# Transposes of the identity that nobody reads, ahead of and between the products of a vision tower's last attention

## The diff under test

`keep_clock(n)` issues n transposes of the 128x128 identity into a corner of a PSUM bank, which nothing reads. Sixteen go ahead of the `proj` products, behind a wait for the copy of x2T, which reads that bank. For images 1 to 3, two go between the first scores and the sum of the image before, and two behind the second scores.

```diff
+SCORE_EXTRA, SUM_EXTRA = 2, 16
...
         fr = psum[:, 2:4, :]
         bk = psum[:, 4:8, :]
+        clock_ps = fr[:, 1, 384:512]
...
             def trig_end(c):
+                need(pe, f_act, FRONT_ACT, "x2Tb", min(c + 1, CHUNKS - 1) if isinstance(c, int) else c + 1)
+                keep_clock(SUM_EXTRA)
                 need(pe, t_act, TRIG_ACT, "csT", c)
                 for t in range(NT):
                     i = mm(acc_flat[0:TT, D * t:D * t + D], csT[:, TT * t:TT * t + TT], proj_w[:, :], start=True, stop=True)
...
+            def keep_clock(n):
+
+                for _ in range(n):
+                    tr(clock_ps, ident[:, :], ident[:, :])
+
             def back_end(c, trig_c, fill):
 
                 for i in range(IMGS):
                     scores(0, i, c)
+                    if i:
+                        keep_clock(SCORE_EXTRA)
                     if i:
                         weighted(i - 1, c, trig_c)
                     else:
                         fill(0)
                     scores(1, i, c)
                     if i == 0:
                         fill(1)
+                    else:
+                        keep_clock(SCORE_EXTRA)
                 weighted(IMGS - 1, c, trig_c)
```

## The program it belongs to

```python
h = concat(cls_tok, concat(cls, patches @ W + b) + pos_emb)        # 64 x 145 x 128
h = h + L0_attn(layernorm(h))   # one inner learning step per image, 8 heads of 16
h = h + L0_ffn(layernorm(h))    # silu(sum_n cos(x / w_n + b_n) @ pc + sum_n sin(...) @ ps), 64 angles
h = h + L1_attn(layernorm(h))   # one causal head of width 64, layer norm
h = h + L1_ffn(layernorm(h))    # the last attention, then a mixture of experts:
    scores = einsum('bqhd,bkhd->bhqk', q, k) / sqrt(16)            # 8 heads of 16
    attn = softmax(scores)
    o = einsum('bhqk,bkhd->bqhd', attn, v) @ Wo + bo
    t = layernorm(x + o) * ln1_g + ln1_b
    out = expert[argmax(t @ gate_W + gate_b)](t) * max(softmax(...))   # 8 experts, 128 -> 512 -> 128
```

## Baseline

| what | value |
|---|---|
| time, median of 3 runs | 3065.7 us (3063.1 to 3066.38) |
| the profiled execution's own time | 3060.95 us |
| span of the profile | 3059.2 us |
| PE (TensorE matmul) busy | 2235.1 us, 73% |
| DVE (VectorE) busy | 2028.9 us, 66% |
| ACT (ScalarE) busy | 1675.9 us, 55% |
| POOL (GpSimd) busy | 573.6 us, 19% |
| chain that ended last, by engine | PE 40%, DVE 21%, issue 13%, ACT 11% |
| L1455 in that chain | 5% |
| L1469 in that chain | 4% |
| mean granted TensorE clock | 0.796 of full |

### Profiler output for the unedited kernel

How to read it: one execution, slowest core, us unless ns; L and a number is a source line. 1 busy time by engine, 2 the same in 40 slices (tenths; PEclk the granted TensorE clock), 3 DMA queues, 4 the chain that set the end, 5 groups by cost and what they waited for, 6 DMA issues and landing times.

```text
span 3059.2 us, 56400 instructions
## 1 busy us (share of the span) xinstructions
PE 2235.1 (73%) x20869; PEld 1478.9 (48%) x20869; DVE 2028.9 (66%) x4750; ACT 1675.9 (55%) x1520; POOL 573.6 (19%) x499
## 2 busy tenths in 40 slices
PE   3678787877787878777777878787878767454776
PEld 3435454545454535454545444454545344334665
DVE  2487787776858585858585868686777865332443
ACT  0276566665656575656574747565666656111332
POOL 0011030302121111212121212030303020103333
PEclk6687887878888787979787878787878868657998
DMA  7412030303030303030303021111301000005564
GB/s 96 51 16 32 13 43 13 43 13 44 13 44 5 45 8 47 9 48 9 48 9 47 9 36 21 27 30 15 42 13 21 1 9 1 8 4 155 156 167 110
DMA packets 159188, 116.34 MB, mean 38 GB/s; under 512 B 39703, under 2 KB 149207, under 8 KB 158928
## 3 DMA queue, kind: packets, MB, share of 16 engines
q1 hardware_dynamic: 143760, 95.97, 20.1%
q0 software_dynamic: 15104, 16.57, 2.0%
q10 hardware_dynamic: 64, 0.20, 0.0%
HBM read 95.64 MB, written 17.74 MB: 37 GB/s over the span
## 4 chain that ended last, share of the span: by engine, by line
PE 40%; DVE 21%; issue 13%; ACT 11%; POOL 5%; DMA 5%; SPq 4%; DVEq 0%; ACTq 0%; POOLq 0%
PE psum L1346 7%; ACT trig_buf L1102 6%; PE psum L1281 6%; DVE kbuf L763 5%; PE psum L1455 5%; PE psum L1469 4%; DVE m L830 3%; POOL rstd L504 3%; DMA trig_buf<-expert_rows 3%; ACT trig_buf L1169 3%; PE psum L1301 2%; PE psum L1570 2%; DVE kbuf L771 2%; PE psum L1266 2%; DVE bn L691 2%
## 5 line engine op out<-in xcount | busy, mean ns | idle before, releaser
L1102 ACT ACTIVATE trig_buf<-kbuf 128x2320 f32<-128x2320 int16 x512 | 1067.7, 2135 | 140.8 <-PE psum L1346 109.1
L1346 PE MATMUL psum<-trig_buf,trig_w 128*32 128x290 f32 x8192 | 689.0, 464 | 140.3 <-ACT trig_buf L1102 94.0
L763 DVE TENSOR_SCALAR kbuf<-x2T,lut_s,lut_b 128x580 int16<-128x580 f32 x1024 | 553.6, 602 | 51.6 <-issue 44.7
L1346 PEld LDWEIGHTS psum<-trig_buf,trig_w 128*32 128x32 f32 x8192 | 236.1, 119 | 445.7 <-ACT trig_buf L1102 189.8
L773 DVE TENSOR_SCALAR kbuf<-kbuf 128x4640 int16<-128x4640 int16 x256 | 350.7, 1370 | 8.8
L1281 PE MATMUL psum<-patches,patch_w 96*128 96x143 f32 x1024 | 265.0, 426 | 50.5 <-DMA patches<-in_x_dram 39.9
L1281 PEld LDWEIGHTS psum<-patches,patch_w 96*128 96x128 f32 x1024 | 229.9, 264 | 83.8 <-DMA patches<-in_x_dram 45.0
L501 POOL TENSOR_SCALAR ve<-mv 116x5 f32<-116x5 f32 x80 | 29.7, 372 | 1166.6 <-DVE mv L696 1166.6
L1169 ACT ACTIVATE trig_buf<-psum 73x1160 f32<-73x1160 f32 (+1 forms) x128 | 145.1, 1134 | 188.4 <-PE psum L1455 188.2
L830 DVE TENSOR_REDUCE m<-psum 73x8 f32<-73x1160 f32 (+1 forms) x128 | 173.7, 1357 | 93.9 <-PE psum L1437 93.9
L1455 PE MATMUL psum<-qk_room 32*73 32x145 f32 (+1 forms) x2048 | 151.9, 439 | 112.5 <-ACT trig_buf L1169 110.0
(11 more groups left out here) (281 smaller groups left out, 3459.6 us busy)
## 6 DMA issues: line engine op xcount, KB each, us to landing
patches<-in_x_dram SPq DMA_DIRECT2D x192, 143.0 KB, 4.4
patches<-in_x_dram SPq DMA_DIRECT2D x192, 142.3 KB, 6.0
trig_buf<-in_L_ffn_W_dram SPq DMA_DIRECT2D x88, 256.0 KB, 3.3
trig_buf<-expert_rows SPq DMA_DIRECT2D x44, 258.0 KB, 3.8
trig_buf<-in_L_ffn_b_dram SPq DMA_DIRECT2D x44, 64.0 KB, 3.5
out_dram<-attn_room,tail_ids POOLq DMA_INDIRECT x88, 3.9
expert_rows<-rows,row_index POOLq DMA_INDIRECT x80, 4.4
trig_buf<-b_cols SPq DMA_DIRECT2D x44, 2.0 KB, 3.3
```

Of the source, the lines that this page charges most:

```text
L763: i = v.tensor_scalar(kbuf[:, b, 1, j], x2T[:, :], lut_s[:, n:n + 1], lut_b[:, n:n + 1], ALU.mult, ALU.add)
L1102: a.activation(trig_buf[:, g % 2, cs], kbuf[:, g % KB, cs], ACT.Sin, bias=MINUS_PI, scale=FROM_LUT).then_inc(t_act, 1)
L1346: i = mm(acc_ps[32 * j:32 * j + 32, half, 0:HALF], trig_w[:, at:at + 32], trig_buf[:, g % 2, cs, j, HALF * half:HALF * half + HALF], start ...
```

## Measured

Run time stayed within half a per cent, up by 0.42%.

Over 20 runs of each on the same chips the changed kernel took 3087.27 us (median; 3051.93 to 3117.12), the kernel before 3068.72 us (3056.33 to 3075.73): 18.6 us or 0.6% apart. The ratio is 1.0042, 95% interval 1.0021 to 1.0062; it is lower than the ratio of the medians because it is taken over fast runs alone, which leaves out the 7 runs of the changed kernel that are over 1.5% above its fastest. It is slower by 0.4 to 0.6%, and its runs lie 65 us apart where those of before lie 19 us apart. The profiled execution of it took 3100.69 us (span 3098.9 us), that of before 3060.95 us, so the two traces lie further apart than the medians do; what the traces give per chunk is firm, their sums over a run are not.

The account below looks back on a forecast made before the run. It took each chunk as one serial chain between TensorE and ScalarE, with the clock staying low in the attention; 1.95 + 1.4 = 3.4 us a chunk, times 16, gave +54 us: 3120 us, predicted as 3119 us, range 3040 to 3130.

Parts of the forecast that it names:

- The direction: Whole kernel: slower by over 0.2% at chance 0.72, within 0.2% 0.04, faster by over 0.2% 0.24.
- The sixteen on the path: Ahead of proj, and so of silu and exp: sixteen transposes at full clock, all on the path, about 1.95 us a chunk.
- The pairs: In the attention: pairs ahead of a sum delay second scores, 3 x 0.48 = 1.4 us; those behind second scores cost nothing.
- The two terms together: Per chunk: sixteen ahead of proj plus pairs ahead of sums, 1.95 + 1.4 = 3.4 us.
- The clock falls as before: Behind proj: idle time keeps its 4.6 us of ScalarE work, so the granted clock falls as before.
- 12 more transposes probably don't either: Scores, embedding and sums, 1468.37 to 1478: already without a long gap at low clock; 12 more transposes probably don't raise it.
- bring it back in the attention: Rival, attention: full clock saves some 9 us a chunk against 2.7 us extras, near 2965 us; faster by over 0.2%: 0.24.

## Review

### Why the prediction had the direction right and the size wrong

The main cause of the loss of 0.4 to 0.6%: sixteen transposes stand on the serial path ahead of each chunk's first exp, and three pairs ahead of the sums, and that costs 3.5 us in a chunk whose attention runs at the half clock; in some of the 16 chunks the clock now comes back to full inside the attention and stays, and those chunks give back 5.4 us there, which leaves a small loss. In the profiled execution four chunks did: they take 21.23 us from the first exp to the closing transposes, the other steady chunks (2 to 12, counted from 0) 28.0 to 28.5 us, and every steady chunk of the kernel before 26.67 us.

**The direction** was right: slower was forecast (3119 us, +53 us), and 3087.27 us was measured against 3068.72 us, ratio 1.0042 (1.0021 to 1.0062). The loss, 18.6 us between the medians, was about a third of what was forecast. The direction was in part luck: it held because few enough chunks ran at full clock, and the forecast had none. By the sum below some nine of the 13 chunks that have embedding products in their attention would have turned it (an estimate).

**The sixteen on the path**: forecast 1.95 us a chunk, measured 1.64 us (the first exp came 7.13 us behind the first score product, 5.49 us before), 1.71 us in three chunks. The forecast's own price, 16 x 0.12, gives 1.9 us; the proj products began 1.73 us later, and took 1.25 us where they took 1.35. TensorE had indeed no slack ahead of proj. With a ScalarE delay of 1.5 us in their place the median was 13 us (0.42%) above that of before, against 18.6 us here, and as many chunks came back (four), so no effect of the sixteen is seen that an idle delay does not have.

**The pairs**: forecast 1.4 us a chunk at half clock, measured 1.86 us (28.53 against 26.67 us with the pairs alone): 0.62 us for each pair ahead of a sum, where the forecast took two times 0.24. Those behind the second scores were forecast as free, and are: with them alone the ratio was 1.0003 (0.9988 to 1.0018). The two terms together were forecast at 3.4 us and came to 3.50 us in a chunk at half clock throughout; that they come so near is luck, since one was too high and the other too low.

**The clock falls as before** was right: the idle time behind proj stayed at 4.59 us, and in every steady chunk the clock fell during it or at most 0.6 us behind its end. The forecast read the fall off one chunk, where it came as the idle time ended; in 9 of the 11 steady chunks of the kernel before it came over 2 us earlier, 4.3 to 4.6 us behind the first score product. The Trainium skill, "TensorE: Matmul & The Clock Gate", section "HAM oscillation — how this bites in real kernels", describes the same pattern for a wait for DMA: a burst of products, then the wait, then a throttled burst in every round. The trace agrees for this wait for ScalarE, with 4.59 us of idle time and a granted clock of 0.50 from at most 0.6 us behind it.

**The step that failed** is "12 more transposes probably don't either", said of raising the clock and carried to all 16 chunks: the forecast put the return of the clock at nothing, and in the profiled execution it came in four chunks, each of which took 6.3 us less than one at half clock throughout (7.3 us less up to the closing transposes, 1.0 us more behind them). The forecast took the clock as one state for the whole kernel, because all 2048 sum products of the kernel before took the same time. Two things were hidden in it. First, whether the clock comes back at the embedding depends on when things happen and needs no added work: with the first exp held up by 1.5 us and no transposes at all, 5 chunks of 16 came back where none had before, and in each of the five the clock had fallen 4.3 to 4.4 us behind the first score product, while in the steady chunks that did not come back it had fallen at 5.4 us or later. In the changed kernel it was 7.82 to 7.87 us in the four, and 7.78 us or less, or 8.86 us or more, in the others. What makes that moment the right one was not separated. The page "TensorE: Matmul & The Clock Gate" of the Trainium skill, section "The HAM clock gate (the 'warmup' mystery)", says that the monitor runs freely and is not aligned to the kernel, so that the moment of a change depends on where the work happens to lie; by that rule the number of such chunks should vary from run to run. The trace agrees as far as it can show it: neighbouring chunks with the same instructions differ, and the changed kernel's runs lie 65 us apart against 19 us before: its three slowest runs (3113 to 3117 us) have a mean granted clock of 0.793 to 0.795, its four fastest (3052 to 3078 us) 0.809 to 0.821. Second, whether the clock stays is up to the pairs: over the profiles of all variants 9 of 9 chunks that came back kept it with all the pairs, 2 of 4 with those behind the second scores alone, 0 of 9 without any, and there it was lost within 4 us (the chunk with the delay alone: full clock from 678.7 to 681.9 us, then half for 14 us). The prediction named "bring it back in the attention" as the other side, with some 9 us a chunk saved against 2.7 us of extras; a chunk that came back took 5.4 us less than before up to the closing transposes, its pairs included, since the embedding and the scores ahead of it stay at half clock and ScalarE's exps (1.13 us) bound part of the rest.

**The sum with the right terms** (an estimate from these rows): 15 x 1.64 + 16 x 1.86 = 54.4 us if no chunk comes back, close to the forecast; each chunk that does takes off 28.5 - 21.2 = 7.3 us and costs 1.03 us more in the closing part. 18.6 us would be what remains with between five and six such chunks; how many a run at the median had is not shown. For the profiled execution, with four, the sum gives 29 us, and its span was 39.7 us longer than that of before.

**Left out** of that sum: the rest of the loop round, between attentions. In the traces it is 11.8 us longer over 15 chunks (1711.3 to 1723.1 us), with TensorE at half clock for 521 us there in place of 453. Part of it can be that the profiled execution of before was among its quicker ones (3060.95 us) and that of the changed kernel among its slower ones (3100.69 us); how it splits was not separated.

### What to carry to other kernels

Products that nobody reads, put in to keep TensorE's clock up, are free only where they stand in time that TensorE would idle: six of the twelve here were free, the sixteen and the other six cost 3.5 us a chunk. A serial wait of 4.6 us behind the sixteen undid what they were to keep up, so look first at whether such a wait can be shortened or filled (not tried here), and only then at the work ahead of it. Read the granted clock round by round: a median hides that the same code runs in two ways, and try the plain delay as a control, since here it did as much as the sixteen transposes. Where a variant's runs lie 65 us apart, one profile does not stand for its median.

### What the runs showed of the hardware beyond that

- At the start of each of 10 loop rounds TensorE stands still for 3.2 to 4.7 us in the kernel before with nothing to wait for that the profile shows (43.3 us over the run). With 16 added transposes a chunk and no pairs, a second such gap of 3.7 to 5.6 us stands behind the first group of products (47.4 us over the run, 1.5%); with the sixteen and the six behind the second scores the extra gaps come to 56 us; with 6, 12 or 28 added there is no second one. Without it the sixteen alone would have cost about 29 us and not 76 (an estimate that takes the whole gap as lost). What brings it is open: it does not grow with the number of transposes, and that it is the loading of instructions is argued, not shown. The instruction queue of the kernel with 22 has 191 packets where that of the kernel before has 180, but the one with 16 has 181, as many as the changed kernel, which has no second gap.
- TensorE can be busy without a gap over 0.4 us for nearly 10 us at half clock (scores, embedding, scores, sums) and not get the full clock back, in any of the 11 steady chunks of the profiled execution before; with 1.5 us of delay ahead of it five chunks do. Where the clock came back, in 22 chunks over the changed kernel and all variants, it rose 0.9 to 1.1 us behind the end of the embedding products in 21, and 1.7 us behind it in one.
- The two kernels in which four chunks came back and kept the clock (the change, and the delay with all the pairs) have runs 65 and 52 us apart over 20 and 12 runs; all others have 15 to 25 us, over 5 to 20.
